# Causal and L2 attention: padding rows set by instructions, a lead of 26 steps, another order on SyncE

## The diff under test

The twelve transfers that fill the padding rows of qT and kT go, with their source tiles. In their place GpSimd sets all of qT to 0 and ScalarE copies the constant 1 into all of kT, one ring slice at a time, before their turns; the loads of the stacks then overwrite the rows of pieces, the zeros of qT meet the ones of kT in the padding. The row scores lead by 26 steps instead of 32. GpSimd splits the maxima at step 6 instead of ahead of step 0, TensorE transposes them at step 8 instead of 3, ScalarE copies them out at step 9 instead of 4. SyncE issues the write of the high pieces, then the maxima, then the rest. Some other operations move by one or two steps, and the wait for the reload of X moves from a block of its own to VectorE's stream.

```diff
+EARLY = 26
+        def ahead(t, n):
+            return divmod(GROUPS * t + n + EARLY, GROUPS)
         def pe_step(pe, t, n):
...
-            if has(t + 2):
-                if n == 0:
-                    pe.wait_ge(S[f"stacked{(t + 2) % RING}"], 64 * ((t + 2) // RING + 1))
-                wait_if(pe, S["nmax"], GROUPS * (t + 2) + n + 1 - NBANKS)
-            if t == -2 and n == 0:
-                pe.wait_ge(S["kset"], 96)
+            b, k = ahead(t, n)
+            if has(b):
+                if k == 0:
+                    pe.wait_ge(S[f"stacked{b % RING}"], 64 * (b // RING + 1))
+                wait_if(pe, S["nmax"], GROUPS * b + k + 1 - NBANKS)
             for r in range(2):
                 if has(t):
                     pe_scoresT(pe, t, n, r)
-                if has(t + 2):
-                    pe_scores(pe, t + 2, n, r)
+                if has(b):
+                    pe_scores(pe, b, k, r)
         def pe_turn(pe, t):
...
-                if has(t + 1) and n == 3:
+                if has(t + 1) and n == 8:
                     pe_transpose_m(pe, t + 1)
...
-                if has(t - 1) and n == 8:
+                if has(t - 1) and n == 10:
                     pe_transpose_o(pe, t - 1)
...
-                if has(t - 1) and n == 11:
+                if has(t - 1) and n == 12:
                     pe_output(pe, t - 1)
-                if has(t + 1) and n == 13:
+                if has(t + 1) and n == 14:
                     pe_project_v(pe, t + 1)
# ScalarE
-                if has(t + 1) and n == 4:
+                if has(t + 1) and n == 9:
                     act_mT(act, t + 1)
# VectorE
-                if has(t + 2):
-                    dve_max(dve, t + 2, n)
+                b, k = ahead(t, n)
+                if has(b):
+                    dve_max(dve, b, k)
# GpSimd
         def pool_turn(pool, t):
-            if has(t + 1):
-                pool_maxima(pool, t + 1)
             for n in range(GROUPS):
                 if causal and has(t):
                     pool_keep(pool, t, n)
+                if has(t + 1) and n == 2 * GROUPS - EARLY:
+                    pool_maxima(pool, t + 1)
# SyncE
         def sp_turn(sp, t):
+            if has(t + 4):
+                sp_stack_parts(sp, t + 4, [("hi", hi, "hi")])
             if has(t + 1):
                 sp_maxima(sp, t + 1)
             if has(t + 4):
+                sp_stack_parts(sp, t + 4, [("mid", mid, "mid"), ("lo", lo, "lo")])
                 sp_stacks(sp, t + 4)
# ahead of the turns: ScalarE, VectorE, GpSimd, SyncE
+                one = constants["v1"][:, 0, 0, 0, COLS - 1:COLS]
+                for b in range(RING):
+                    nc.scalar.copy(kT[:, b], one[:, :, None].to_broadcast([P, SIDE, SEQ])).then_inc(S["kset"], 1)
...
+                if reloaded is not None:
+                    dve.wait_ge(reloaded, 32)
...
+                for b in range(RING):
+                    nc.gpsimd.memset(qT[:, b], 0.0).then_inc(S["qset"], 1)
...
-                for s in range(2):
-                    for of, to in (("zeros_bf", qT[SLOT * s + ROWS:SLOT * s + NROWS]), ("zeros_bf", kT[SLOT * s + ROWS:SLOT * s + NROWS]),
-                                   ("ones_bf", kT[SLOT * s + NROWS:SLOT * s + WROWS])):
-                        n = to.shape[0]
-                        sp.dma_start(to.rearrange("p a b i -> p (a b) i"),
-                                     constants[of][:, None, :].to_broadcast([n, RING * SIDE, SEQ])).then_inc(S["kset"], 16)
```

More of the change, by code:

```diff
@@ L583, in narrow_constants @@
               "v1": ([P, 2, PER, HEADS, COLS], F32, 1.0), "mhalf": ([P, PER], F32, -0.5),
-              "ones": ([1, P], F32, 1.0), "ones_bf": ([3, SEQ], BF16, 1.0),
-              "zeros_bf": ([13, SEQ], BF16, 0.0)}
+              "ones": ([1, P], F32, 1.0)}
     made = {name: ctx.enter_context(nc.sbuf_tensor(name, shape, dt)) for name, (shape, dt, _) in shapes.items()}
@@ L1251, with paired_attention @@
 K_SLOTS = {"hi": slice(1, 6, 2), "mid": slice(0, 5, 4), "lo": slice(2, 3)}
-def paired_attention(nc, stage, kind, X, ident, ident_bf, constants, weights, masks=None):
+def paired_attention(nc, stage, kind, X, ident, ident_bf, constants, weights, masks=None, reloaded=None):
     causal, l2 = kind == "causal", kind == "l2"
@@ L1292, in paired_attention @@
             stacked0 stacked1 stacked2 stacked3 scores nmax msplit m3 m_tr mT m_written m_in0 m_in1
-            scoresT expd v_mm v1 pv oU turned rinv o o_tr oT r x set wqk kset""")
+            scoresT expd v_mm v1 pv oU turned rinv o o_tr oT r x set wqk qset kset""")
         if causal:
@@ L1366, in pe_project_v @@
             wait_if(pe, S["x"], b - 1)
+            wait_if(pe, S["mT"], b + 1)
             for it in range(PER):
@@ L1374, in pe_transpose_m @@
             wait_if(pe, S["v1"], b)
+            wait_if(pe, S["o"], 2 * (b - 1))
             for it in range(PER):
@@ L1434, in pe_turn_back @@
             wait_if(pe, S["oU"], b + 1)
-            wait_if(pe, S["mT"], upto(b + 3))
+            wait_if(pe, S["v1"], upto(b + 2))
             wait_if(pe, S["x"], b)
@@ L1444, in pe_transpose_o @@
             wait_if(pe, S["o"], 2 * b + 2)
+            wait_if(pe, S["mT"], upto(b + 3))
             for it in range(PER):
@@ L1458, in pe_turn @@
             for n in range(GROUPS):
-                if has(t) or has(t + 2):
+                if has(t) or has(ahead(t, n)[0]):
                     pe_step(pe, t, n)
@@ L1549, in act_turn @@
                     act_square(act, t + 4) if l2 else act_hi(act, t + 4)
-                if has(t - 1) and n == 9:
+                if has(t - 1) and n == 11:
                     act_oT(act, t - 1)
@@ L1553, in act_turn @@
                     act_hi(act, t + 4)
-                if has(t + 1) and n == 14:
+                if has(t + 1) and n == 15:
                     act_v1(act, t + 1)
@@ L1626, in dve_turn @@
                     dve_rest(dve, t + 4)
-                if has(t - 1) and n == 12:
+                if has(t - 1) and n == 13:
                     dve_residual(dve, t - 1)
@@ L1710, in sp_maxima, with sp_stack_parts @@
                 sp.dma_start(qT[SLOT * s + NROWS:SLOT * s + WROWS, b % RING], of[s]).then_inc(S[f"m_in{b % 2}"], 16)
-        def sp_stacks(sp, b):
-            for name, part, signal in (("hi", hi, "hi"), ("mid", mid, "mid"), ("lo", lo, "lo")):
+        def sp_stack_parts(sp, b, parts):
+            for name, part, signal in parts:
                 sp.wait_ge(S[signal], b + 1)
@@ L1718, in sp_stacks @@
                     sp.dma_start(to, part[:, a:a + 1, :].to_broadcast([P, n, SEQ])).then_inc(S["written"], 16)
+        def sp_stacks(sp, b):
             sp.wait_ge(S["written"], 96 * b + 96)
             wait_if(sp, S["scoresT"], GROUPS * (b - 3))
+            if b < RING:
+                sp.wait_ge(S["qset"], b + 1)
+                sp.wait_ge(S["kset"], b + 1)
             for a, to in enumerate((qT, kT)):
@@ L2530, in network @@
         ffn0("f1")
[L2531 to L2535, removed]
+        paired_attention(nc, "a2", "causal", X, ident, ident_bf, constants, narrow["a2"][0], {"steps": steps, "tri": tri}, reloaded)
         ffn1("f2")
```

## What the kernel has to compute

```python
# 16 heads of width 8; x is layer-normed first
# L1_attn_a (causal)
scores = einsum('bhqd,bhkd->bhqk', q, k) / sqrt(8)
scores = where(tril, scores, -inf)
ctx = einsum('bhqk,bhkd->bhqd', softmax(scores), v)
x = x + ctx.reshape(b, n, 128) @ Wo + bo
# L1_attn_b (L2)
q, k = l2norm(q) / sqrt(8), l2norm(k) / sqrt(8)
attn = softmax(einsum('bhnd,bhkd->bhnk', q, k) / temperature)
x = x + (attn @ v).reshape(b, n, 128) @ proj_w.T + proj_b
```

## The kernel as it stood

| | |
|---|---|
| median of 3 runs | 1665.78 us (1661.71 to 1668.32) |
| profiled execution | 1652.8 us, span 1651.0 us |
| TensorE busy | 1270.7 us (77%) |
| VectorE, ScalarE, GpSimd busy | 1006.0, 691.6, 504.8 us |
| causal attention: first row scores, first and last transposed scores | 879.4, 904.7, 1030.2 us |
| L2 attention: the same three | 1269.3, 1304.5, 1438.4 us |
| TensorE busy of 20 us, causal, 944 to 964 us | 19.15 us, granted clock 1.00 |
| TensorE busy of 20 us, L2, 1350 to 1370 us | 17.22 us, granted clock 1.00 |
| X reloaded for the causal stage: transfer issued, all engines start | 846.21, 852.8 us |

### Profiler output for the unedited kernel

One profiled execution on the slowest core, in us unless ns is written; L12 is line 12 of the kernel. 1 busy time (PEld: TensorE's weight loads), 2 busy tenths in 40 slices (PEclk: granted clock), 3 DMA queues, 4 the chain that ended last, 5 costly groups with the idle time before them and its releaser, 6 DMA issues. The chain is left out here.

```text
span 1651.0 us, 28725 instructions
## 1 busy us (share of the span) xinstructions
PE 1270.7 (77%) x8808; PEld 818.3 (50%) x8808; DVE 1006.0 (61%) x3462; ACT 691.6 (42%) x1587; POOL 504.8 (31%) x730
## 2 busy tenths in 40 slices
PE   7898974354788888942626988799993788779998
PEld 5676753342344455532514664456662343346665
DVE  5877766633577776657315662576673777167766
ACT  6787860112667666410211555222221376522222
POOL 4533330372355654511733554100002331010000
PEclk9999995585789998965755898799995599879999
DMA  3000004022878888640246320000005342000001
GB/s 122 1 1 0 1 4 118 14 32 58 247 227 255 239 227 240 178 121 3 36 59 151 97 72 4 15 15 19 19 15 100 83 108 50 2 15 20 19 19 36
DMA packets 143339, 125.56 MB, mean 76 GB/s; under 512 B 12355, under 2 KB 137622, under 8 KB 143222
## 3 DMA queue, kind: packets, MB, share of 16 engines
q1 hardware_dynamic: 137590, 119.91, 26.7%
q0 software_dynamic: 5632, 4.20, 1.9%
HBM read 68.17 MB, written 54.00 MB: 74 GB/s over the span
## 5 line engine op out<-in xcount | busy, mean ns | idle before, releaser
L1591 DVE TENSOR_REDUCE a_nmax<-a_ps_n 128x2 f32<-128x512 f32 (+1 forms) x256 | 150.4, 619 | 75.7 <-PE a_ps_n L1397 42.8
L1905 ACT ACTIVATE f_act_h<-f_ps_a 128x512 f32<-128x512 f32 x136 | 81.2, 597 | 268.3 <-PE f_ps_a L1877 268.3
L1927 DVE SCALAR_TENSOR_TENSOR X<-f_ps_y,f_gate,X 128x128 f32<-128x128 f32 x544 | 153.2, 344 | 43.3 <-PE f_ps_y L1889 41.6
L1889 PEld LDWEIGHTS f_ps_y<-f_w,f_hT 128*128 128x128 f32 x1088 | 142.2, 192 | 73.7 <-issue 60.9
L1525 ACT ACTIVATE a_pT<-a_ps_w 128x512 f32<-128x512 f32 (+1 forms) x256 | 134.2, 545 | 99.2 <-PE a_ps_w L1382 97.8
L1170 POOL TENSOR_SCALAR a_sneg<-a_sneg,a_nmax 128x256 f32<-128x256 f32 x128 | 125.6, 983 | 130.6 <-DVE a_nmax L1080 130.5
L1889 PE MATMUL f_ps_y<-f_w,f_hT 128*128 128x128 f32 x1088 | 144.3, 276 | 8.5 <-DVE f_hT L1919 8.5
L1877 PE MATMUL f_ps_a<-f_zT,f_w 128*128 128x512 f32 x272 | 142.9, 608 | 0.0
L1878 PE MATMUL f_ps_b<-f_zT,f_w 128*128 128x512 f32 x272 | 142.0, 604 | 0.0
L1080 DVE CUSTOM_DVE_ANT_0 a_sneg<-a_ps_n,a_shifted 128x256 f32<-128x256 f32 x256 | 98.0, 421 | 68.2 <-PE a_ps_n L757 61.6
L1919 DVE TENSOR_TENSOR f_hT<-f_ps_b,f_act_h 128x512 f32<-128x512 f32 x136 | 94.1, 692 | 73.9 <-PE f_ps_b L1878 63.9
(11 more groups left out here) (326 smaller groups left out, 2798.3 us busy)
## 6 DMA issues: line engine op xcount, KB each, us to landing
a_scr<-a_psb SPq DMA_DIRECT2D x64, 514.0 KB, 8.1
a_shifted<-a_scr SPq DMA_DIRECT2D x64, 512.0 KB, 5.4
f_w<-in_experts SPq DMA_DIRECT2D x34, 192.0 KB, 2.4
a_stacks<-a_hi SPq DMA_DIRECT2D x32, 192.0 KB, 2.3
a_qT<-a_stacks SPq DMA_DIRECT2D x32, 192.0 KB, 3.4
a_kT<-a_stacks SPq DMA_DIRECT2D x32, 192.0 KB, 4.3
a_stacks<-a_mid SPq DMA_DIRECT2D x32, 128.0 KB, 1.9
f_wd<-in_W_down SPq DMA_DIRECT2D x4, 512.0 KB
```

The source lines that it names most:

```text
L1591: nc.vector.tensor_reduce(pair_columns(nmax[:, b % 2, it, :], quad, s), scores_bank(b, n)[:, :, 0:keys_of(it)], AX.X, ALU.max, negate=True ...
L1889: mm = nc.tensor.matmul(ps_y[c % 2][:, t, :], hT[:, c % 2, t * P:(t + 1) * P], w[:, k, 2, :], start=True, stop=True)
L1927: added = nc.vector.scalar_tensor_tensor(x, ps_y[c % 2][:, t, :], gate[:, c * CT + t, bass.ds(e + k, 1)], x, ALU.mult, ALU.add)
```

## Expected

It took TensorE as busy 16 to 19 us of every 20 after each attention's start, so it priced starts and new waits in turns: -7 (causal start) + 4 (L2 start) + 2 (turns) = -1 us, giving 1665 us, range 1654 to 1677.

## On the chip

The kernel now needs 0.75% more time.

The changed kernel took 1671.0 us against 1659.2 us for the kernel before (medians of 20 runs each): a ratio of 1.0075, with an interval of 1.0055 to 1.0094. It is slower by 0.75%. The profiled executions, one of each kernel, have spans of 1666.3 and 1651.0 us, 15.3 us apart, so 3.4 us more than the medians.

| part of the profiled execution | before | after | difference |
|---|---|---|---|
| causal: reload of X issued to first transposed scores | 846.21 to 904.7 | 844.48 to 897.5 | -5.5 us |
| causal: first to last transposed scores | 904.7 to 1030.2 | 897.5 to 1024.8 | +1.8 us |
| L2: ScalarE's first instruction to first transposed scores | 1242.85 to 1304.5 | 1236.62 to 1305.0 | +6.7 us |
| L2: first to last transposed scores | 1304.5 to 1438.4 | 1305.0 to 1451.4 | +12.5 us |
| all the rest | | | -0.2 us |

A forecast was written before the change was run, and what follows sets the result against it.

The forecast's parts named there:

- within 0.5%: Whole kernel: time stays within 0.5% of the kernel before, chance 0.52; faster 0.24, slower 0.24.
- the term for the turns: Turns of the causal and L2 attention: new waits as the maxima are written behind the high piece, 2 us in all.
- The causal start: Start of the causal attention: without padding transfers on SyncE's queue, first transposed scores about 7 us sooner than 904.7.
- sets that cost little: Causal start: the sets run while the reload of X is still under way, so they cost little.
- The L2 start: Start of the L2 attention: sets on ScalarE and GpSimd delay the chain by about 5 us; about 4 us later.
- a slack of 2.96 us: L2 start: slack at the first copy, set against ScalarE's copies of some 2 us each.
- The maxima's rows: Turns: written after step 9 behind the high piece, they land close to the turn's end of 17.1 us; 2 us allowed.
- The strongest rival: Maxima's rows 1.5 to 2 us late in all eight L2 turns and some causal: 1677 us; slower side 0.24.
- the gain at the start: Stage starts: a lead six steps shorter helps the causal start, gives back little in L2, where scores await batch 2.

## Review

### Why the prediction of no change was wrong

The prediction was 1665 us, -1 us against the kernel before, with 52% on "within 0.5%". The measured ratio is 1.0075 (1.0055 to 1.0094), 11.9 us more by the medians of 20 runs each. That 1671.0 us still lies between the 1654 and 1677 us that were given is luck: those bounds counted from a median of three runs, 1665.8 us, and twenty runs of the kernel before give 1659.2. The step that failed is the term for the turns (a turn handles one batch, in 16 steps whose order is fixed on every engine): 2 us were allowed for new waits in them, and from the first to the last transposed scores the L2 attention took 12.5 us more in the profile, the causal one 1.8.

The main cause is the new schedule of the L2 attention's turns. With the schedule (the lead, the places of the steps and SyncE's order) put back there alone, the kernel took 1659.5 us, a ratio of 0.9962 (0.9937 to 0.9987). With it changed there alone, it took 1679.8 us, a ratio of 1.0080 (1.0053 to 1.0108).

Point by point:

- The causal start was to gain 7 us, with sets that cost little. Right: from the first standardised x to the first transposed scores the profile has 7.2 us less, as the high pieces are issued in 0.92 us and no longer in 4.57 us behind the padding transfers. But GpSimd's sets cost 1.7 us after the reload, which leaves 5.5 us.
- The L2 start was to lose 4 us. Right in kind, too small: 6.7 us. The working took ScalarE's four copies (about 8 us, measured 7.29) less a slack of 2.96 us of ScalarE. ScalarE wasn't what the chain waited for: GpSimd's four sets (7.07 us) were. VectorE's first standardised x comes 5.8 us later after the stage's first instruction, and its wait for GpSimd rose from 1.15 to 5.36 us. The two starts nearly cancel, and the kernel with the sets alone took 1660.4 us, a ratio of 0.9979 (0.9944 to 1.0014).
- The maxima's rows were to land close to the turn's end, with 2 us lost in all. In the changed kernel's profile that wait is small: the matmuls waited 1.0 us in all for these rows in the L2 attention, in two places. With the maxima written first again that wait was gone, the kernel took 1670.5 us, and the ratio, 1.0042 (1.0009 to 1.0074), doesn't settle whether the order has a share. That was the only new wait that the prediction looked for. The strongest rival that it named, 1677 us by rows 1.5 to 2 us late in each of the eight turns, had the direction right, by a wait that came to 1.0 us. (Single waits of 3 us for these rows do occur: 3.1 us in the profile with only the L2 attention changed, 3.3 us with its lead at 32 steps and all else as changed.)
- What it left out, first: shifting steps in a fixed order makes waits elsewhere. In the L2 attention the maxima are now split at step 6, ahead of the norm of q and k that stands at the same step; TensorE's wait for the scaled q and k rose from 14.5 to 17.3 us in all. The output at step 12 follows the copy of o at step 11, and waited 5.8 us in all, 0.5 before. The wait for exp rose from 4.7 to 9.6 us, and 5.4 us of waits for the residual went. At full clock a middle turn took 17.10 us before, 17.30 with the new places and order and a lead of 32, and 17.80 with the whole new schedule.
- Second: the six steps of row scores that the shorter lead saves at the start of a stage come back near its end, in the turn that handles the seventh of the eight batches. In the L2 attention it took 17.1 us instead of 14.7. The prediction counted the gain at the start and not this.
- Third: TensorE's clock. The turns of the second to fourth batch of the L2 attention ran at 1.00 before and at 0.91 after, one fall to the lower of its two levels (1.2 of 2.4 GHz) in each turn, and took 19.1 to 19.5 us instead of 17.10 to 18.40. The last turn, with the same work in both kernels, took 16.9 instead of 14.3 us at 0.76 instead of 0.94. An estimate from these rows: the share of the clock that wasn't granted, times the length, adds up to 8.8 us over the eight turns before and 20.3 us after, and a middle turn that lost 1.7 us of clock in this way took 1.3 to 1.5 us longer, so some 9 to 10 of the 12 us came with the clock.

Over the runs the clock shows too. The kernel with the new schedule in the L2 attention alone had a mean granted clock of 0.8326, the one with it in the causal attention alone 0.8437 (12 runs each, same chip), and the kernel before 0.8376 there (23 runs), so the new schedule goes with a lower clock in one attention and a higher one in the other. Within the 20 runs of the changed kernel a fitted line gives 9.4 us more for each 0.01 less; three sets of runs of the kernel before give 9.8, 9.0 and 5.1 us. By the first of these, some 10 of the 22.4 us between the means of those two kernels come with the clock, and by the last some 6. A fitted line doesn't say what causes what.

The causal attention has no norm in this chain. Its middle turns were 15.4 to 15.5 us in both kernels where the clock was full. In the three profiles with its old schedule two or three of its turns for the second to sixth batch had a fall of the clock (16.8 us at 0.89 for one of them before); in the six with a lead of 26 steps there, none had. With only its schedule changed, and the sets, the kernel was faster than before.

The Trainium skill, "TensorE: Matmul & The Clock Gate", section "A second HAM failure mode: psum-queue depth-cycling", says of one kernel that frequent short idles of TensorE between groups of matmuls made its clock swing between the two levels. The changed kernel's trace agrees in that both came together in the L2 attention, more short waits and one fall per turn; two other profiles don't bear it out.

It isn't shown that the waits cause the falls. With the sets alone, so with the old schedule and its waits (4.5 us for exp, 14.7 us for the scaled q and k), one profile has a middle L2 turn of 18.9 us at a clock of 0.86:

```profile
1349.10:1368.00 18.90, 16.79 (x159) 8.20 (x159) 13.76 (x29) 12.17 (x35) 5.52 (x13) 0.86 0.36 88
```

And with the new places and a lead of 32 steps TensorE waited as long for exp (9.9 us) and for the copy of o (6.0 us) as with the whole new schedule, and two middle turns ran at 1.00. In the profiles, one per kernel, the turns of the third and fourth batch ran at 1.00 in two of three kernels with the old schedule in the L2 attention, in both with the new places and a lead of 32, and of the three with the lead, the places and the order all new only one had one of the two turns at 1.00.

What stays open is how the loss divides inside the L2 attention. With its lead back at 32 steps, places and order new, the ratio was 1.0030 (1.0002 to 1.0057): between 0.9962 with all of the old schedule there and 1.0075 with all of the new. With the lead at 32 steps in both attentions it was 1.0059 (1.0032 to 1.0087). By the first of the two, some 0.7% go to places and order and 0.4% to the lead, by the second nearly all to places and order; the kernels ran on different chips, and the intervals of 1.0030 and 1.0059 overlap that of 1.0075. At full clock the places and order cost only 0.2 us in a middle turn, and the mean clock of the runs at 1.0030 was 0.8397 against 0.8412 for the kernel before on the same chip, some 1.4 of the 4.9 us between their means by the fitted line. So most of their share probably lies at the ends of the stage; no run isolates that. Whether the norm's delay behind the maxima matters for the time wasn't settled either.

### What to carry to other kernels

When steps move in a fixed order on several engines, write down for each moved step who waits for it next on every engine, for each variant that shares the code: the same schedule that fitted the causal attention cost 1% of the kernel's time in the L2 attention, which has one more chain (squares, norm, scaling) through the same steps; that this chain is the reason is likely and not shown. Work that a shorter lead takes out of the start comes back at the end (here 2.4 us in one turn), and belongs in the sum. When an instruction is put ahead of a stage on two engines, take each engine's own slack: here the one with the smaller slack, GpSimd, set the delay. Where TensorE's stretches run at full clock before, price a change at both levels: here a turn is 17.8 us at full clock and 19.1 to 19.3 us with one fall. And compare per-turn times only together with the granted clock, since one profile of the old schedule showed 18.9 us for a turn that takes 17.1.

### What the runs showed of the hardware

An odd lead removed the overlap of matmuls. With an even lead, transposed and row scores on opposite halves of the rows started at the same time (1344.77 and 1344.77 us); with a lead of 29 they stood on the same half and started 0.11 to 0.13 us apart, and a middle turn took 18.60 us at full clock instead of 17.30 with a lead of 32, with TensorE busy for 15.65 us instead of 14.35. The Trainium skill, "TensorE: Matmul & The Clock Gate", section "Part 3: Packing small matmuls — row/col tiling", says that small matmuls in different row groups of the array run at once; the traces agree.

The mean granted clock of an execution differed between runs of the same kernel, and the times with it by more than the change made: the changed kernel took 1663.2 us in a run at 0.842 and 1683.3 us in one at 0.825.

A set on GpSimd took as long in bf16 as in f32: four of 128x2048 in bf16 took 7.07 us, one of 128x2048 in f32 took 1.80 us. ScalarE's copy of one constant into 128x2048 bf16 took 1.82 us each (7.29 us for four).
